# Attention product inside block 0 and layer 3's bias product behind block 12, in a fused two-layer convolution kernel

**Trace summary.** One profiled execution on the slowest core, in us unless ns is written; L12 is line 12 of the kernel. 1 busy time (PEld: TensorE's weight loads), 2 busy tenths in 40 slices (PEclk: granted clock), 3 DMA queues, 4 the chain that ended last, 5 costly groups with the idle time before them and its releaser, 6 DMA issues.

```text
span 4268.4 us, 129656 instructions
## 1 busy us (share of the span) xinstructions
PE 4089.7 (96%) x49344; PEld 3153.3 (74%) x49344; DVE 2998.0 (70%) x5336; ACT 2170.3 (51%) x3270; POOL 1407.0 (33%) x1125
## 2 busy tenths in 40 slices
PE   5999999999999997999999999999999999999995
PEld 4999999999999997766666666666666666666662
DVE  7778888888888887566666666666666666666666
ACT  2555555555555553344644644654654554564554
POOL 3111111111111111444443543444443443444441
PEclk7999999999999998999999999999999999999998
DMA  1344444444444443835435535534634534544632
GB/s 42 84 121 124 125 125 125 125 124 125 125 125 125 125 125 98 192 84 129 116 89 134 126 84 122 137 87 109 144 84 115 134 91 108 137 99 98 142 83 69
DMA packets 366300, 486.27 MB, mean 114 GB/s; under 512 B 30048, under 2 KB 292448, under 8 KB 341600
## 3 DMA queue, kind: packets, MB, share of 16 engines
q1 hardware_dynamic: 362928, 484.73, 45.9%
q10 hardware_dynamic: 3248, 0.24, 0.1%
HBM read 350.65 MB, written 134.22 MB: 114 GB/s over the span
## 4 chain that ended last, share of the span: by engine, by line
PE 87%; DVE 6%; ACT 3%; issue 3%; POOL 1%; ACTq 0%; DMA 0%; DVEq 0%; SPq 0%; POOLq 0%
PE bank L853 22%; PE bank L682 19%; PE bank L837 13%; PE bank L674 11%; PE bank L667 8%; PE bank L872 5%; PE bank L890 5%; PE bank L881 4%; DVE gate L1419 1%; PE bank L842 1%; ACT t_gate L1036 1%; DVE split L1379 1%; ACT t_out L1041 1%; DVE t_out L1131 1%; ACT t_gate L1013 1%
## 5 line engine op out<-in xcount | busy, mean ns | idle before, releaser
L853 PE MATMUL bank<-split,w_hi 128*128 128x512 f32 x4608 | 1209.1, 407 | 0.0
L628 POOL TENSOR_TENSOR split<-rawc,split 64x640 fp32r<-64x640 f32 (+1 forms) x512 | 785.4, 1534 | 819.6 <-DVE split L1379 781.1
L853 PEld LDWEIGHTS bank<-split,w_hi 128*128 128x128 f32 x4608 | 833.9, 190 | 189.5 <-issue 19.5
L968 ACT ACTIVATE res<-bank 128x512 f32<-128x512 f32 x1024 | 556.2, 595 | 802.5 <-PE bank L674 802.5
L1390 DVE SCALAR_TENSOR_TENSOR gate<-bank,col_o,t_gate 64x512 f32<-64x512 f32 x512 | 380.7, 744 | 823.7 <-ACT t_gate L1013 765.9
L682 PE MATMUL bank<-t_out,res 128*64 128x68 f32 x24576 | 844.1, 225 | 2.5 <-DVE res L1205 2.5
L674 PE MATMUL bank<-t_out,res 64*128 64x134 f32 x8192 | 835.4, 281 | 3.2 <-DVE res L1187 3.2
L1013 ACT ACTIVATE t_gate<-bank,col_o 64x512 f32<-64x512 f32 x512 | 350.2, 684 | 949.3 <-PE bank L853 944.6
L682 PEld LDWEIGHTS bank<-t_out,res 128*64 128x64 f32 x24576 | 771.3, 137 | 68.3 <-DVE res L1205 2.8
L1187 DVE TENSOR_TENSOR res<-res,bank 128x512 f32<-128x512 f32 x1024 | 658.2, 684 | 197.9 <-ACT res L968 184.1
L674 PEld LDWEIGHTS bank<-t_out,res 64*128 64x128 f32 x8192 | 734.0, 187 | 3.7 <-DVE res L1187 3.6
(11 more groups left out here) (140 smaller groups left out, 3233.9 us busy)
## 6 DMA issues: line engine op xcount, KB each, us to landing
rawc<-l_out SPq DMA_DIRECT2D x192, 576.0 KB, 7.5
res<-in_x SPq DMA_DIRECT2D x256, 256.0 KB, 3.0
l_out<-res SPq DMA_DIRECT2D x256, 256.0 KB, 2.3
stage<-l_out SPq DMA_DIRECT2D x512, 128.0 KB, 2.9
res<-l_out SPq DMA_DIRECT2D x128, 512.0 KB, 6.8
out_y<-t_out SPq DMA_DIRECT2D x256, 256.0 KB, 3.1
rawc<-l_out SPq DMA_DIRECT2D x64, 544.0 KB, 7.2
stage<-in_L_conv_pw_w ACTq DMA_DIRECT2D x4, 32.0 KB, 3.2
```

The lines of the kernel that those rows point to most:

```text
L628: pool.tensor_tensor(low, rawc[lanes, slot, half * HALF_ROWS + lo:half * HALF_ROWS + hi, :], low, ALU.subtract).then_inc(split_done, 1)
L853: mm = nc.tensor.matmul(acc[:, :], w_hi[:, t, :], window(slice(0, P), i % 2, t), start=False, stop=(t == 8), skip_group_check=True)
L968: nc.scalar.activation(z[:, par, c, :, :].rearrange("p m u -> p (m u)"), bank[(1, 5)[par] + c][:, :], ACT.Copy, scale=SLOPE).then_inc(z_sc ...
```

**Timings so far.**

- median of 3 runs: 4269.52 us (4269.36 to 4279.39)
- profiled execution, its own time: 4270.2 us
- its span in the profile: 4268.4 us
- TensorE busy: 4089.7 us, 96%
- VectorE busy: 2998.0 us, 70%
- ScalarE busy: 2170.3 us, 51%
- GpSimd busy: 1407.0 us, 33%

**Computes.**

```python
def _L1_conv_ref(x, ...):
    y = ln2d(x, ln1_w, ln1_b)             # norm over (h, w) of each channel
    y = pw(y, pw1_w, pw1_b)               # 64 -> 128 channels
    y = dwconv3(y, dw_w, dw_b)            # depthwise 3x3
    y = simple_gate(y)                    # x1 * x2, 128 -> 64 channels
    s = y.mean(axis=(2, 3), keepdims=True)
    w = jax.nn.sigmoid(pw(s, sca_w, sca_b))   # channel attention
    y = y * w
    y = pw(y, pw2_w, pw2_b)
    x = x + beta1 * y
    y2 = ln2d(x, ln2_w, ln2_b)
    y2 = pw(y2, pw3_w, pw3_b)             # "layer 3" below, 64 -> 128
    y2 = simple_gate(y2)
    y2 = pw(y2, pw4_w, pw4_b)
    return x + beta2 * y2
```

**Patch.** The attention product (`wsca` by `gtot`) is issued between the low and the high part of block 0 instead of behind block 0. The two bias products of layer 3 (`wbd3` by `ln2ab`) are issued behind the convolution of block 12 instead of ahead of it. On VectorE the addition that makes `bias3` goes from slot 11, where it stood between the scaling of layer 3's weights and their two copies, to slot 12, behind the gating of block 12; the scaling now counts on `w3_ready` itself, and layer 3 waits for 4 counts an image instead of 3. A helper for the input's split is cut into its halves, which are called in the same order as before.

```diff
@@ TensorE
-            def conv_block(b, i):
+            def conv_block(b, i, between):
...
                             nc.tensor.matmul(CONV_BANKS[(i + half) % 4][:, :], w_lo[lanes, t, :],
                                              window(lanes, half, t), start=(t == 0), stop=False,
                                              skip_group_check=True)
+                between()
                 acc = CONV_BANKS[i % 4]
...
                 for i in range(SLOTS):
                     if tail and i == LN2_AT + 2:
                         swap_stats(b - 1)
+                    def between():
+                        if tail and i == 0:
+
+                            pe.wait_ge(gtot_ready, b)
+                            if not (isinstance(b, int) and b == 1):
+                                pe.wait_ge(gate2_ready, (b - 1) * TAIL)
+                            nc.tensor.matmul(spare[:, 4:5], wsca[:, :], gtot[:, :], start=True,
+                                             stop=True).then_inc(sca_done, 1)
+
+                    if conv:
+                        conv_block(b, i, between)
+                    else:
+                        between()
                     if tail and i == LN2_AT + 3:
 
                         pe.wait_ge(ln2_ready, b)
...
                         mm.then_inc(b3_done, 1)
-                    if conv:
-                        conv_block(b, i)
-                    if tail and i == 0:
-
-                        pe.wait_ge(gtot_ready, b)
-                        if not (isinstance(b, int) and b == 1):
-                            pe.wait_ge(gate2_ready, (b - 1) * TAIL)
-                        nc.tensor.matmul(spare[:, 4:5], wsca[:, :], gtot[:, :], start=True,
-                                         stop=True).then_inc(sca_done, 1)
...
                         if i == FFN_AT:
-                            pe.wait_ge(w3_ready, 3 * b)
+                            pe.wait_ge(w3_ready, 4 * b)
                         ffn_block(b - 1, i - FFN_AT)
@@ VectorE
                     if tail and i == LN2_AT + 2:
-                        nc.vector.tensor_scalar(w3_rows_b[:, :], w3_rows[:, :], ln2ab[:, 0:1], None, ALU.mult)
+                        nc.vector.tensor_scalar(w3_rows_b[:, :], w3_rows[:, :], ln2ab[:, 0:1], None,
+                                                ALU.mult).then_inc(w3_ready, 1)
+                        dve.wait_ge(w3_ready, 4 * b - 3)
+                        nc.vector.tensor_copy(w3_part[:, 0, :], w3_rows_b[:, :]).then_inc(w3_ready, 1)
+                        dve.wait_ge(w3_ready, 4 * b - 2)
+                        nc.vector.tensor_tensor(w3_part[:, 1, :], w3_rows_b[:, :], w3_part[:, 0, :],
+                                                ALU.subtract).then_inc(w3_ready, 1)
+                    if tail and i == LN2_AT + 3:
                         dve.wait_ge(b3_done, b)
                         nc.vector.tensor_tensor(bias3[:, :], spare[:, 8:10], col[:, PW3B1:PW3B2 + 1],
                                                 ALU.add).then_inc(w3_ready, 1)
-                        dve.wait_ge(w3_ready, 3 * b - 2)
-                        nc.vector.tensor_copy(w3_part[:, 0, :], w3_rows_b[:, :]).then_inc(w3_ready, 1)
-                        dve.wait_ge(w3_ready, 3 * b - 1)
-                        nc.vector.tensor_tensor(w3_part[:, 1, :], w3_rows_b[:, :], w3_part[:, 0, :],
-                                                ALU.subtract).then_inc(w3_ready, 1)
```

More of the change, by code:

```diff
@@ L1363, in norm_coefs, with split_half @@
                 dve.sem_inc(ln2_ready, 1)
-            def split_chunk(b, c):
+            def split_half(b, c, half):
                 slot, q = c % 2, b * CHUNKS + c
@@ L1369, in split_chunk @@
                     dve.wait_ge(conv_done, (q - 1) * BLOCKS)
-                if c == 0:
+                if c == 0 and half == 0:
                     nc.vector.memset(split[:, slot, 0, :].bitcast(F32), 0.0)
-                if c == CHUNKS - 1:
+                if c == CHUNKS - 1 and half == 1:
                     nc.vector.memset(split[:, slot, 2 * PART_ROWS - 1, :].bitcast(F32), 0.0)
                 dve.wait_ge(chunk_normed, q + 1)
[L1377 to L1381, removed]
+                lo, hi = part_rows(c, half)
+                nc.vector.tensor_copy(split[:, slot, half * PART_ROWS + lo:half * PART_ROWS + hi, 1:W + 1],
+                                      rawc[:, slot, half * HALF_ROWS + lo:half * HALF_ROWS + hi, :]
+                                      ).then_inc(split_hi, 1)
             def gate_block(b, i, tail):
@@ L1438, in _ @@
             dve.wait_ge(pads_zeroed, 1)
-            split_chunk(0, 0)
+            for half in range(2):
+                split_half(0, 0, half)
             def batch(b, conv, tail, nxt):
@@ L1447, in batch @@
                         if i % BLOCKS == 0:
-                            split_chunk(*following)
+                            for half in range(2):
+                                split_half(*following, half)
                     if tail and i == 0:
```

**Outcome.** Change in run time: -0.22%.

| | before | after |
|---|---|---|
| median | 4272.53 us (13 runs, 4268.89 to 4282.05) | 4263.38 us (13 runs, 4261.10 to 4267.73) |
| profiled span | 4268.4 us | 4260.5 us |

The ratio is 0.9978, 95% interval 0.9969 to 0.9986: 9 us faster, between 6 and 13 us. Busy times hardly move (TensorE 4087.9 us, VectorE 2994.5 us), so what changed are waits.

The account below looks back on a forecast made before the run. The prediction took TensorE, busy 96% of the span, to set the pace from the second image on. Adding 5 us for the attention product and -7 us for the bias product gave -2 us: 4267.5 us, between 4257 and 4278.

Parts of the forecast that it names:

- 5 us lost by the attention product: Block 0, its gating, the table load and the sigmoid move back 0.3 to 0.4 us in each of 15 images.
- 7 us gained by the bias product: Ahead of block 12 the stall of some 1.35 us goes; layer 3 starts 0.5 us sooner in each of 15 images.
- What layer 3 gains: Layer 3 waits for the addition behind VectorE's gating of block 12, starting near 2037.9 instead of 2038.44: -7 us over 15 images.
- this 0.5 us: Layer 3's sooner start per image: gating ends near 2037.6, addition near 2037.75, layer 3 starts near 2037.9 instead of 2038.44.
- The feed-forward part keeps some of it: Behind layer 3's start, the feed-forward loop may keep a part of the 7 us gained; no size given.
- The first half: At block 0, the earlier attention product moves the block, its gating, the table load and the sigmoid back 0.3 to 0.4 us.
- the second half: Behind block 0, the sigmoid's delay of 0.3 to 0.4 us reaches the second product in each of 15 images: +5 us.
- TensorE sets the pace from the second image on: Whole kernel from the second image: TensorE is busy 96% of the span, and each stall shifts what follows.

**Why the time fell, and what the prediction had right and wrong.**

The forecast was 2 us faster, no change that counts, between 4257 and 4278 us, as the sum of 5 us lost by the attention product and 7 us gained by the bias product. The kernel became 9 us faster (ratio 0.9978, 0.9969 to 0.9986), inside the range; the sum was short in the bias part, where 14 us were measured instead of 7. The cause of the gain is the bias product's new place. With the bias part alone the kernel took 0.9968 of the time before (14 us less), with the attention product alone 1.0011 (5 us more). Ahead of block 12 (of the 32 in which an image is convolved) TensorE stood still for some 1.35 us in each image until VectorE had finished the second norm's coefficients; behind the block they are long done.

**What layer 3 gains: right in its mechanism, too small in its size.** The prediction said that the stall goes, but that layer 3 would then wait for the bias addition behind VectorE's gating of block 12 and start only 0.5 us sooner, some 7 us in all. That wait appeared (13.9 us in 16 steps), and layer 3 started 0.63 us sooner in an ordinary image, about 0.8 us in the first and last: 9.8 us. The mis-sized term is this 0.5 us: gating, addition and signal let layer 3 start 0.1 us sooner an image than was summed up. That the addition's place is the limit was shown by making it ahead of the gating: the start came another 0.69 us sooner and the time fell to 0.9950.

**A fall-out of the stall that was not forecast.** In the profiled execution before, two of the 15 stalls were followed by a stretch at TensorE's lower clock level, 1.2 GHz, and the 18 low products issued with block 12 took 3.91 instead of 2.38 us. With the stall gone these two stretches are missing: 3.05 us, so that from the second norm's statistics to layer 3 the profiled steps save 12.9 us.

**The feed-forward part keeps some of it: it did not.** Its slots became 0.13 us an image longer (1.9 us in all), but they did so by 0.1 us too when the attention product alone was moved, and not more when layer 3 started yet 0.69 us sooner. So a sooner start is handed on in full. The 0.1 us most likely has another source, which the forecast passed over: with the helper for VectorE's split of the input cut in two, VectorE zeroes a padding row between two copies instead of ahead of them, and the layer 3 product that waits for VectorE behind them waits 1.03 to 1.05 us instead of 0.94 us in an ordinary image. That fits in every kernel with the cut helper, but no run puts the zeroing back alone.

**The attention product: the sum right by luck, the path wrong.** The prediction had block 0, its gating, the table load and the sigmoid move back by 0.3 to 0.4 us, and charged that to each of 15 images, 5 us. The first half holds: the sigmoid ends 5.34 us behind the sum instead of 4.98. The failed step is the second half, that this reaches the second product. VectorE's scaling of that product's weights stands between them, and it ends when GpSimd's split of the input ends a piece, in both kernels some 6.0 to 6.4 us behind the sum in an ordinary image; starting it 0.35 us later only shortened it, from 1.07 to 0.73 us in the median of all steps. The Trainium skill's page "SBUF — State Buffer", section "Who interferes with whom", says that a VectorE operation in one of its two-port modes, which a scaling like this one can enter, and a GpSimd operation exclude each other for the whole instruction; the traces agree, with 0.285 us where GpSimd is idle and 0.63 to 1.43 us beside its pieces. Moving the scaling to ScalarE showed the hidden term: then the second product starts 5.55 us behind the sum with the attention product behind block 0 and 5.91 us with it between the parts, 0.36 us in each image.

What it did cost lies mostly in one step. In the first step with a tail (image 1 convolved, image 0 finished), VectorE makes other statistics ahead of the sum, which comes only when block 0 is nearly done; between the parts TensorE stood still for 1.83 us, then ran the high part at a mean granted clock of 0.57, and the second product of that step came 3.03 us later. With the product left behind block 0 in that step alone, this was gone, and the 15 layer 1 steps took 2.9 us less. That is most of the 4.0 us by which they are longer with both parts than with the bias part alone. The 5 us measured for the attention product alone are these 3 us and, in its profiled execution, 1.3 us in the feed-forward slots, so the agreement with the 5 us forecast was luck. The prediction read the sum's time from one ordinary image and took it for all.

**TensorE sets the pace from the second image on: right.** The waits that were saved came back in the time: the addition made ahead of the gating saved 0.69 us an image, 10.3 us in 15, and the layer 1 steps took 11.0 us less.

**What to carry to other kernels.**

Before an operation is made earlier, look at what the engine behind it is waiting for: here the attention product had 1.9 us to spare, and the scaling behind it ended with GpSimd's piece, so neither an earlier nor a slightly later product could show. When a wait is moved off a full engine, look for the operation that ends last in its new place (here an addition behind a gating) and put that first as well. Read the first and last steps of a pipeline apart from the ordinary ones: here a stall in the first step alone took back 3 us of the 11.6 us that the other part had saved. After a helper is cut up, compare the order of each engine's operations as well as the order of the calls: here a zeroing of 0.17 us moved between two copies.

**What the runs showed of the hardware.**

A held operation shows as a long busy one, not as a wait. The scaling of layer 3's weights took 1.38 to 1.40 us where it began 0.02 to 0.03 us ahead of GpSimd's product and 0.28 us where it began 0.09 us ahead of it; the cast behind it was then held instead, for 1.19 us. No run moved this scaling, so what its hold costs layer 3 is not shown. Lines of the kernel after, in the step of the last image convolved:

```profile
4067.19 0.28 DVE L1475 TENSOR_SCALAR w_rows_b<-w_rows,ln2ab 128x128 f32<-128x128 f32 x1
4067.28 1.33 POOL L637 TENSOR_TENSOR part<-res,part 128x512 fp32r<-128x512 f32 x1 [10.01 <-ACT part L1030]
4067.50 1.19 DVE L1478 CAST w_part<-w_rows_b 128x128 fp32r<-128x128 f32 x1
```

Short stalls of a TensorE that is else busy can be followed by a stretch at 1.2 GHz. In the two profiled executions that have the stall ahead of the bias product, four of the 30 steps with a convolution show one behind or across slot 12, at 1.5 us each; in the six without it, none of 90. Where TensorE stood still for 1.83 us between the parts of block 0 in the first step, all four profiled executions show one, and the four with the product behind block 0 show none. Lines of the kernel before: two of its timeline, then its windows line from 2501.7 to 2505.6 us:

```profile
2501.21 0.60 PE L903 MATMUL bank<-ln2ab,wbd 128*128 128x1 f32 x4 [1.34 <-DVEq L1363]
...
2501.74 3.91 PE L837 MATMUL bank<-split,w_lo 64*128 64x512 f32 x18
```

```profile
2501.70:2505.60 3.90, 3.90 (x20) 2.81 (x21) 2.46 (x6) 1.95 (x3) 1.28 (x1) 0.56 0.00 0
```

TensorE stood still for 1.34 us, and the low part then took 3.91 us at a mean granted clock of 0.56.
